# A mixture-of-experts kernel: seven pairs and two singles last, from row buffers of their own, results read back in three groups, row numbers loaded eight at once

**Profile.** One profiled execution on the slowest core, in us unless ns is written; L12 is line 12 of the kernel. 1 busy time (PEld: TensorE's weight loads), 2 busy tenths in 40 slices (PEclk: granted clock), 3 DMA queues, 4 the chain that ended last, 5 costly groups with the idle time before them and its releaser, 6 DMA issues.

```text
span 396.9 us, 12286 instructions
## 1 busy us (share of the span) xinstructions
PE 319.6 (81%) x4430; PEld 260.0 (66%) x4430; DVE 275.9 (70%) x759; ACT 232.3 (59%) x478; POOL 197.9 (50%) x275
## 2 busy tenths in 40 slices
PE   7777978888778897873998987879799889989910
PEld 5555756567466665663877875759689768878910
DVE  5989997696976869775665785367556646445772
ACT  4686977484974749623537674346556646546710
POOL 6203056474754637575175747464435553634282
PEclk9999999898998969765589999699989998989975
DMA  7230304014050310101323222443644673323486
GB/s 259 102 118 21 134 2 167 22 43 141 10 181 7 111 36 13 42 29 34 56 49 61 55 55 70 120 100 73 205 130 134 220 197 101 94 49 53 134 324 220
DMA packets 47722, 39.45 MB, mean 99 GB/s; under 512 B 32550, under 2 KB 39084, under 8 KB 47664
## 3 DMA queue, kind: packets, MB, share of 16 engines
q1 hardware_dynamic: 42480, 28.62, 25.0%
q0 software_dynamic: 4320, 8.47, 6.7%
q10 hardware_dynamic: 864, 1.57, 1.1%
HBM read 15.16 MB, written 12.21 MB: 69 GB/s over the span
## 4 chain that ended last, share of the span: by engine, by line
PE 40%; DVE 22%; ACT 11%; another core or an unknown queue 10%; issue 10%; DMA 4%; POOL 1%; SPq 1%; DVEq 0%; ACTq 0%; POOLq 0%
PE bank L1294 5%; DVE Pm L942 4%; PE scores L1278 4%; PE bank L1262 3%; PE bank L1419 3%; PE bank L1421 3%; PE scores L1421 3%; PE bank L1420 3%; PE scores L1419 3%; PE bank L1441 3%; PE scores L1420 3%; DVE stats L866 3%; PE bank L1439 2%; DVE Vexp L914 2%
## 5 line engine op out<-in xcount | busy, mean ns | idle before, releaser
L639 POOL DMA_INDIRECT by_token<-y_sb,row_meta x71 | 75.4, 1062 | 82.1 <-ACT y_sb L811 68.2
L1183 DVE SCALAR_TENSOR_TENSOR hid<-scores,silu 128x512 f32<-128x512 f32 x71 | 47.9, 689 | 60.1 <-ACT silu L820 21.1
L551 POOL DMA_INDIRECT by_expert<-token_rows,rows_to x64 | 64.0, 1000 | 47.1 <-PE bank L1294 20.1
L1278 PE MATMUL scores<-qT,Kexp 32*128 32x128 f32 (+1 forms) x1024 | 44.9, 297 | 24.0 <-DVE Pm L942 19.5
L1278 PEld LDWEIGHTS scores<-qT,Kexp 32*128 32x128 f32 x1024 | 38.3, 203 | 34.7 <-DVE Pm L942 26.7
L820 ACT ACTIVATE silu<-bank 128x512 f32<-128x512 f32 x71 | 41.0, 598 | 30.4 <-PE bank L1421 14.3
L827 ACT ACTIVATE hid_hi<-hid 128x512 f16<-128x512 f32 x71 | 44.2, 629 | 24.1 <-DVE hid L1183 15.9
L1189 DVE TENSOR_TENSOR Kexp<-hid,hid_hi 128x512 f16<-128x512 f32 x71 | 50.1, 721 | 9.1 <-ACT hid_hi L827 3.5
L1441 PE MATMUL bank<-w_hi,Kexp 128*128 x248 | 44.5, 222 | 2.3 <-issue 2.3
L1439 PE MATMUL bank<-w_hi,hid_hi 128*128 x248 | 44.8, 222 | 1.5 <-issue 0.9
L1294 PE MATMUL bank<-Pm,Vexp 128*32 128x64 f32 (+1 forms) x1024 | 39.4, 287 | 7.2 <-issue 5.7
(11 more groups left out here) (305 smaller groups left out, 729.1 us busy)
## 6 DMA issues: line engine op xcount, KB each, us to landing
w_raw<-in_w_pack_dram SPq DMA_DIRECT2D x8, 768.0 KB
x_all<-in_x_tok_dram SPq DMA_DIRECT2D x8, 256.0 KB
cT<-in_ctx_t_dram SPq DMA_DIRECT2D x8, 256.0 KB
out_dram<-x_all ACTq DMA_DIRECT2D x6, 256.0 KB
by_expert<-pad_row SPq DMA_DIRECT2D x9, 130.0 KB
by_token<-y_sb,row_meta POOLq DMA_INDIRECT x71
by_expert<-token_rows,rows_to POOLq DMA_INDIRECT x64
token_rows<-by_token SPq DMA_DIRECT2D x2, 512.0 KB
```

What stands on the lines that cost most here:

```text
L551: pool.indirect_dma_start(by_expert, bass.IndirectOffsetOnAxis(ap=rows_to[u % 2][:, s, b:b + 1], axis=0), token_rows[u % 2][:, b, s, :], N ...
L639: pool.indirect_dma_start(by_token, bass.IndirectOffsetOnAxis(ap=row_number[:, i % METAS, s, 1:2], axis=0), y_sb[:, k, s, :], None, bounds ...
L1183: dve.scalar_tensor_tensor(hid[:, slot, :], bank[2 + slot], 1.0 / WSCALE, silu[:, slot, :], ALU.mult, ALU.mult).then_inc(hid_done, 1)
L1278: ins = pe.matmul(scores4[:, r, j * SPAN + at:j * SPAN + at + n], Kexp[par][rows, c, 2 * j:2 * j + 2, :], qT[par][rows, c * CH:c * CH + n] ...
```

**Timings so far.**

| | before |
|---|---|
| median of the timed runs | 395.65 us |
| time of the profiled execution | 398.69 us |
| its span | 396.9 us |
| TensorE busy | 319.6 us (81%) |
| VectorE, ScalarE, GpSimd busy | 275.9, 232.3, 197.9 us |
| mean granted TensorE clock | 0.895 |
| readback of unit 6, unit 7: issue to landing | 4.6, 5.7 us |
| issue of the readback of unit 7, after that of unit 6 | 0.42 us |
| the two stores of SyncE to the output, 256 KB each | issued from 393.01 us on |

**Computes.**

```python
# x, ctx: (32, 128, 128) float32; 16 heads; 8 experts, each token goes to the two with the highest bids
q, k, v = layernorm(x) @ Wq + bq, ctx @ Wk + bk, ctx @ Wv + bv
# linear attention by heads over (elu(q)+1, elu(k)+1, v), causal, divided by cumsum(elu(q)+1)
x = x + attention(q, k, v) @ Wo + bo
h = layernorm(x)
bids = sigmoid(h @ conf_w.T + conf_b) * wealth
top_bids, selected = top_k(bids, 2)
combine = sum(one_hot(selected, 8) * softmax(top_bids)[..., None], axis=2)
expert_out[e] = (silu(h @ gate_w[e].T) * (h @ up_w[e].T)) @ down_w[e].T
x = x + einsum('ebsh,bse->bsh', expert_out, combine)
```

**Patch.** Seven pairs and two singles now stand last instead of three pairs and one single, and seven singles stand before them instead of eight. These nine tiles get row buffers and meta buffers of their own, in memory that the first stage has left, so their loads wait for no buffer. The table of rows is read eight numbers at a time. The weights of singles are loaded behind every tile from tile 16 on, where it was behind two of three from tile 17 on. The results are read back in three groups and the last unit: units 0 to 3 when tiles 0 to 30 are stored, units 4 and 5 when 0 to 34 are, unit 6 when 0 to 36 are, unit 7 when all are. For each group VectorE computes whether a later tile holds a row of the group's units; if one does, the group waits for all tiles. The readback buffer of unit 6 is other memory than w_hi now.

```diff
     LATER_PAIRS = PAIRS - FULL
-    LAST_PAIRS = 3
+    LAST_PAIRS = 7
+    LAST_SINGLES = 2
     FIRST_PAIRS = PAIRS - LAST_PAIRS
-    LAST = FIRST_PAIRS + SINGLES - 1
-    EARLY = FULL_UNITS
+    FIRST_SINGLES = SINGLES - LAST_SINGLES
+    LAST = FIRST_PAIRS + FIRST_SINGLES
+    LASTS = LAST_PAIRS + LAST_SINGLES
+    GROUPS = ((LAST, 4), (TILES - LAST_SINGLES - 3, 6), (TILES - LAST_SINGLES - 1, 7))
     SEGS = 2 * E
...
         row_number = row_meta[:].rearrange("p m s c -> p (m s c)").bitcast(U32).rearrange("p (m s c) -> p m s c", m=METAS, s=TB)
+        last_meta = sb("last_meta", [P, LASTS, TB, 2])
+        last_number = last_meta[:].rearrange("p m s c -> p (m s c)").bitcast(U32).rearrange("p (m s c) -> p m s c", m=LASTS, s=TB)
         xgT = sb("xgT", [P, 4, 2, TT], F16)
+
+        def last_rows_of(flat, n):
+            return [flat[:, j * TT:(j + 1) * TT].bitcast(F16).rearrange("p (h t) -> p h t", h=2) for j in range(n)]
+
+        last_xgT = (last_rows_of(xhat[:].rearrange("p b d -> p (b d)"), 2) + last_rows_of(xT[:], 2)
+                    + last_rows_of(kT[:], 2) + last_rows_of(Z[:], 2) + last_rows_of(zinv[:], 1))
+        assert len(last_xgT) == LASTS
         silu = sb("silu", [P, 2, HC * TT])
...
                   + [back_of(rows[:].rearrange("p b s r -> p (b s r)")[:, 0:BACK]) for rows in token_rows]
-                  + [back_of(w[:, 0:2 * BACK].bitcast(F32)) for w in (w_hi, w_lo)])
-        assert len(y_back) == UNITS and EARLY == 6
+                  + [back_of(zser_oT[:].rearrange("p i t -> p (i t)")), back_of(w_hi[:, 0:2 * BACK].bitcast(F32))])
+        assert len(y_back) == UNITS
...
-            return i - FIRST_PAIRS if i < LAST else SINGLES - 1
+            return i - FIRST_PAIRS if i < LAST else i - PAIRS
...
-            return FIRST_PAIRS + j if j < SINGLES - 1 else TILES - 1
+            return FIRST_PAIRS + j if j < FIRST_SINGLES else PAIRS + j
+
+        def meta_of(i):
+
+            return row_meta[:, i % METAS] if i < LAST else last_meta[:, i - LAST]
+
+        def stored_by(i, k):
+
+            return 16 * sum(size(j) for j in range(k, i, 4))
...
-            return q if size(i) == TB else blocks(i) % 2
+            return (blocks(i) + q) % 2
...
-            return 16 * sum(size(j) for j in range(i % 4, i, 4))
+            return stored_by(i, i % 4)
...
                     sp.dma_start(by_expert[bass.ds(at, TT), :].rearrange("(s p) r -> p s r", s=TB), pad_rows).then_inc(padded, 16)
+
+            AT_ONCE = 8
+            rows_held = []
+
+            def row_of(i):
+
+                if i % AT_ONCE == 0:
+                    _, held = nc.values_load_multi_w_load_instructions(
+                        row_at[0:1, bass.ds(i, AT_ONCE)], engines=(mybir.EngineType.SP,), min_val=0, max_val=E * REGION,
+                        skip_runtime_bounds_check_because="the tables hold rows of the experts' regions")
+                    rows_held[:] = held
+                return rows_held[i % AT_ONCE]
...
                         sp.wait_ge(rows, 16 * NB * TOP // 2)
-                at = sp.value_load(row_at[0:1, bass.ds(i, 1)], min_val=0, max_val=E * REGION)
+                at = row_of(i)
                 if at_least(i, 4):
...
-            def load_step(i, k):
-                load_tile(i, k)
-                for j in range(SINGLES):
-                    if i == SINGLE_AT + 3 * j // 2:
-                        load_single(j)
-
-            tiles(sp, load_step)
-
+            def load_last(j):
+
+                i = LAST + j
+                at = row_of(i)
+                sp.dma_start_transpose(last_xgT[j][:, :, 0:size(i) * P], by_expert_halves[bass.ds(at, size(i) * P), 0:2 * D]).then_inc(last_loaded[j], 16)
+                sp.dma_start(last_meta[:, j, 0:size(i)], by_expert[bass.ds(at, size(i) * P), D:D + 2].rearrange("(s p) r -> p s r", s=size(i))).then_inc(last_loaded[j], 16)
+
+            for i in range(LAST):
+                load_tile(i, i % 4)
+                if 0 <= i - SINGLE_AT < SINGLES:
+                    load_single(i - SINGLE_AT)
+            for j in range(LASTS):
+                load_last(j)
             sp.wait_ge(last_table, LAST_TABLE)
-            stored_to = [sp.value_load(early_at[0:1, k:k + 1], min_val=stored_before(LAST + k), max_val=stored_before(TILES + k)) for k in range(4)]
+            stored_to = [[sp.value_load(early_at[0:1, 4 * g + k:4 * g + k + 1], min_val=stored_by(cut, k), max_val=stored_by(TILES, k))
+                          for k in range(4)] for g, (cut, _) in enumerate(GROUPS)]
+            u = 0
+            for g, (cut, under) in enumerate(GROUPS):
+                for k in range(4):
+                    sp.wait_ge(y_stored[k], stored_to[g][k])
+                while u < under:
+                    sp.dma_start(y_back[u], back[u]).then_inc(y_loaded[u], 16)
+                    u = u + 1
             for k in range(4):
-                sp.wait_ge(y_stored[k], stored_to[k])
-            for u in range(EARLY):
-                sp.dma_start(y_back[u], back[u]).then_inc(y_loaded[u], 16)
-            for k in range(4):
-                sp.wait_ge(y_stored[k], stored_before(TILES + k))
-            for u in range(EARLY, UNITS):
-                sp.dma_start(y_back[u], back[u]).then_inc(y_loaded[u], 16)
-            for u in range(EARLY, UNITS):
+                sp.wait_ge(y_stored[k], stored_by(TILES, k))
+            sp.dma_start(y_back[u], back[u]).then_inc(y_loaded[u], 16)
+            assert u == UNITS - 1
+            for u in (UNITS - 2, UNITS - 1):
                 sp.wait_ge(out_done, DVE_OUTS.index(u) + 1)
...
                 for s in range(size(i)):
-                    pool.indirect_dma_start(by_token, bass.IndirectOffsetOnAxis(ap=row_number[:, i % METAS, s, 1:2], axis=0),
+                    number = row_number[:, i % METAS, s, 1:2] if i < LAST else last_number[:, i - LAST, s, 1:2]
+                    pool.indirect_dma_start(by_token, bass.IndirectOffsetOnAxis(ap=number, axis=0),
                                             y_sb[:, k, s, :], None, bounds_check=NT * TOP - 1,
...
-            def last_tiles():
-
-                each_last = [1, TILES - LAST, E]
-                rows = last_row[:].unsqueeze(2).to_broadcast(each_last)
+            N = len(GROUPS)
+            each_last = [1, N, LASTS, E]
+
+            def last_inside():
+
+                rows = last_row[:].unsqueeze(2).to_broadcast([1, LASTS, E])
                 last_entry(dve.tensor_copy(last_row[:], row_at[:, LAST:TILES]))
-                last_entry(dve.tensor_tensor(last_from[:], rows, region[0:1, :].unsqueeze(1).to_broadcast(each_last), ALU.is_ge))
-                last_entry(dve.tensor_tensor(last_under[:], rows, early_to[:].unsqueeze(1).to_broadcast(each_last), ALU.is_lt))
-                last_entry(dve.tensor_tensor(last_from[:], last_from[:], last_under[:], ALU.mult))
-                last_entry(dve.tensor_reduce(last_holds[:], last_from[:].rearrange("p t e -> p (t e)"), AX_X, ALU.max))
-                last_entry(dve.tensor_scalar(early_at[:], last_counts[:], last_holds[:], float(stored_before(LAST)), ALU.mult, ALU.add))
+                dve.wait_ge(early_counts, N)
+                last_entry(dve.tensor_tensor(last_from[:], rows, region[0:1, :].unsqueeze(1).to_broadcast([1, LASTS, E]), ALU.is_ge))
+                last_entry(dve.tensor_tensor(last_under[:], last_row[:].unsqueeze(1).unsqueeze(3).to_broadcast(each_last),
+                                             early_to[:].unsqueeze(2).to_broadcast(each_last), ALU.is_lt))
+                last_entry(dve.tensor_tensor(last_under[:], last_under[:], last_from[:].unsqueeze(1).to_broadcast(each_last), ALU.mult))
+
+            def last_waits():
+
+                last_entry(dve.tensor_reduce(last_in[:], last_under[:], AX_X, ALU.max))
+                for g, (cut, _) in enumerate(GROUPS):
+                    last_entry(dve.tensor_reduce(holds[:, g:g + 1], last_in[:, g, cut - LAST:LASTS], AX_X, ALU.max))
+                dve.wait_ge(early_made, 8 * N)
+                last_entry(dve.tensor_tensor(more_counts[:], more_counts[:], holds[:].unsqueeze(2).to_broadcast([1, N, 4]), ALU.mult))
+                last_entry(dve.tensor_tensor(early_at[:].rearrange("p (g k) -> p g k", g=N), more_counts[:], least_counts[:], ALU.add))
                 assert n_last[0] == LAST_TABLE, n_last[0]
-                assert all(stored_before(LAST + k) == stored_before(LAST) for k in range(4))
...
                 if i == 18:
-                    last_tiles()
+                    last_inside()
+                if i == 19:
+                    last_waits()
...
                 ps = tail_bank(u)[:, 64:64 + UB * E]
+                if any(u == under for _, under in GROUPS):
+                    pe.matmul(tail_bank(u)[:, 96:96 + E], ones_b[:], before[:], start=True, stop=True, skip_group_check=True)
                 pe.matmul(ps, earlier[:], chosen[:].rearrange("p b e -> p (b e)"), start=True, stop=False, skip_group_check=True)
```

(70 more changed lines are left out.)

**After the run.** Change in run time: +1.1%.

The kernel after takes 398.48 us, the median of 10 runs (396.63 to 402.06); the kernel before took 395.76 us in the same session (10 runs, 390.85 to 398.52). The ratio is 1.0112, with a 95% interval of 1.006 to 1.0164: slower by about 1%, where 1.7% faster was forecast. All ratios here are taken from the faster executions alone and leave out those in a slower state, while the medians are of all executions, so a ratio isn't the quotient of two medians (1.0069 for these two).

The account below looks back on a forecast made before the run. TensorE was taken as busy most of the time, stopping where rows are late. Savings of 3 (waits less weights) + 1.5 + 1.3 = 5.8 us, plus 1 us from the clock, gave 395.65 - 6.8 = 388.9 us; range 383 to 394.5 us.

Parts of the forecast that it names:

- 4 us of waits for rows removed: Expert stage, singles: TensorE's waits of 3.80 and 2.25 us were for late rows; about 4 of 6.05 us would go.
- 1 us given back to the weights: Expert stage: loading weights of singles behind every tile instead of two of three would cost 1 us.
- 2.8 us won at the end: After the last pair: reading back unit 7 alone saves 1.5 us, one fewer scatter behind that pair 1.3 us.
- 1 us from the clock: TensorE's clock would fall less after shorter stops, saving 1 us.
- Row numbers take 0.78 us of SyncE's 2.59 us a tile.: SyncE's issue per tile: loading eight row numbers at once removes most of the 0.78 us at seven tiles in eight.
- The groups might wait for all tiles.: Read-back: a row of units 0 to 3 in the last nine tiles adds 10.5 us, some 399 us; slower: chance 0.07.

**Why the prediction was wrong.**

The forecast was 388.9 us, from 4 us of waits for rows removed, 1 us given back to the weights, 2.8 us won at the end and 1 us from the clock. Measured was a ratio of 1.0112 to the kernel before.

**The cause of the measured loss is the new order of the tiles, whose cost the forecast put at nothing.** With three pairs and one single put back to the end and the rest as changed, the ratio is 1.0009 (0.9949 to 1.0069) and the median 392.90 us; with the order as changed and only the weights of the singles spaced as before it is 1.0084 (1.0029 to 1.014) and 398.29 us in the same session. The read-back points, which were put back with the order, aren't the cause: with the new order and without the early read-back of units 0 to 3 the kernel took 399.77 us.

In the traces the loss is seen behind the first 48 blocks. A hidden product is what VectorE forms once for each of the 71 blocks. The 23 blocks left in either order go from first to last hidden product in 52.6 to 54.5 us (four traces) with the new order and in 48.6 to 50.9 us (three traces) with the old: 3.8 us more on the mean (53.7 against 49.9). Two further kernels with the new order, with instructions added and with the column numbers loaded earlier, took 57.5 and 53.1 us. The granted clock isn't the reason: in that stretch it was 0.96 to 1.00 with the new order and 0.93 to 1.00 with the old. From the last hidden product to the end of the core 1.3 us come back, so 2.5 us are left. This count is weaker than the times: from the first to the last of the 71 the four traces took 174.5 to 180.1 us and the three 171.9 to 176.2 us. With one single last instead of two the ratio was 1.0028, with three pairs last instead of seven 1.0023; whether the whole order costs more than each half isn't settled.

Of the 3.8 us, two places are found.
- Ahead of the seven last pairs TensorE stands for 1.5 us while it loads eight column numbers into registers. With the loading moved ahead of the singles, the step between the two hidden products there fell from 4.00 to 2.35 us. This is shown. The load of eight took 2.02 us, 0.25 us each, and begins at an odd place of the table; with one single last it begins at an even place and took 0.60 us. The Trainium skill (Runtime: NRT & Kernel Launch, Instruction fetch mechanics) gives about 200 ns a register for such loads out of HBM. This table lies in SBUF, and the trace has no single figure: 0.25 us each here, 0.09 us each for nine numbers elsewhere in the stage.
- The last two steps between hidden products took 6.7 to 8.0 us in four traces, and 4.1 us in each of the three with the old order, 3.1 us more on the mean. Two dependent singles may explain a part: the second product of a single needs an activation, a product, a copy and a subtraction first (0.60 + 0.69 + 0.63 + 0.69 = 2.6 us), and TensorE waited 0.6 to 1.1 us for that in three of the four traces. The rest is TensorE working slowly, without a named wait: VectorE sat idle for 3.5 us in the longest case, and TensorE was busy for 2.1 of them, in bursts. Why stays open. It isn't the fetch of its instructions, since 128 instructions more ahead of it left VectorE's 3.5 us at the same product; it isn't the DMA load alone, which in the old order was as high (0.92) at the last two steps with TensorE busy throughout; and it also appears with one single last.

**Step by step.**
- "Row numbers take 0.78 us of SyncE's 2.59 us a tile." Right: a tile takes 1.94 us where SyncE runs freely, and 0.13 us of the gap is left.
- "So about 4 us of waits of TensorE go." Wrong, and this is the step that failed first. I read 3.80 and 2.25 us without a named end as waits for rows, because they stood where SyncE was busy. With rows issued faster such waits stayed, at 2.60 and 2.68 us, and the row of the first last tile was issued at 333.6 us and used at 343.5 us. In the 3.80 us of the kernel before it was VectorE that was idle, while TensorE was busy for 2.24 of them; none of the waits that the trace names for TensorE in the singles ended with a load of rows. What a single does wait for is its own chain on ScalarE and VectorE: the waits on `hid_lo` made 3.7 us in the seven singles. The stretch from the first to the 49th hidden product shows no gain clear of its spread either: 126.0 and 123.3 us before, 121.0 to 126.8 us in seven traces of changed kernels.
- "Dense weight loads take 1 us back." No such cost is seen: with the weights loaded as before, the ratio stays at 1.0084.
- "The end gets 2.8 us shorter", 1.5 us because unit 7 alone is read back last and 1.3 us because one fewer scatter stands behind the last pair. The size came out on VectorE and SyncE: from the last hidden product to the end of the last add 14.4 to 14.8 us instead of 17.6 to 18.1 us, 3.3 us less. The reason was right only for the 1.3 us: the last scatter is issued 4.6 to 4.8 us behind the last hidden product instead of 5.9 us. The 1.5 us for the grouping are not what was gained: with unit 7 alone but the old order the stretch stays at 17.8 us, and with units 6 and 7 together and the new order it is 14.8 us. From the last scatter to the read-back of unit 7 it takes 2.7 to 3.1 us with the new order and 4.5 to 5.5 us with the old. And the gain stands against the longer steps just ahead of it: from the third-last hidden product to the end of the last add both orders take about 22 us (21.1 to 22.5 and 21.7 to 22.1 us).
- The end of the kernel got only about 1.3 us of those 3.3 us. GpSimd's closing drain, the queue operation with which the engine ends, is through 6.5 to 6.6 us behind its last add in every trace, and it is issued only after the last scatters and the adds of units 4 and 5. In the old order it was through 0.8 to 1.4 us ahead of SyncE; in the new one it sets the end, 1.7 to 2.4 us after SyncE is done. The room for a gain at the end was the distance to the second-latest engine, and I hadn't looked at it.
- "The groups might wait for all tiles." They don't: units 0 to 3 are read back from 359.9 us on.
- "1 us from the clock." The profiled executions give no base for it: the mean granted clock was 0.895 and 0.891 in two traces of the kernel before and 0.907 and 0.896 in two of the kernel after, and it goes from 0.873 to 0.913 between executions of the kernel after alone.

**What to carry to other kernels.**

Before a transfer at the end is shortened, look up when every other engine is through, its closing drain included: the gain is capped by the next one (here 0.8 to 1.4 us, plus what the same change takes off that engine). When a stretch gets shorter, look at the one ahead of it, and take the supposed cause out alone: here the end was as short without the grouping that was to shorten it. A wait whose end the profile doesn't name isn't evidence for the queue that happens to be late beside it; look for the engine that is idle and the operation that it needs. An order of tiles is a cost to be priced from the trace like any other.

**What the runs showed of the hardware.**

- TensorE's loads of column numbers from SBUF into registers took 0.25 us a number where they began at an odd place of the table (eight numbers in 1.97 to 2.02 us, four in 1.02 us), and less elsewhere: eight in 0.60 us, four in 0.34 us, nine in 0.85 us.
- VectorE's adds took 1.64 to 2.07 us instead of 0.69 us while GpSimd added beside it (1.29 to 1.71 us each). VectorE had no pause from 378.7 to 391.2 us in the kernel after, so these four slow adds were on its chain; before, VectorE waited for unit 6 anyway and only one add was slow. The Trainium skill (SBUF — State Buffer, SBUF: two separate sides) says that the two engines share one pair of ports as an exclusive lock and not as a split of bandwidth. The trace agrees in the main: the first slow add took 2.07 us, near its own 0.69 us and the 1.29 us of the GpSimd add beside it. The three after it took 1.64 to 1.75 us, as long as one add of GpSimd at that time and less than the two times alone (0.69 + 1.26 = 1.95 us).
- The start of the expert stage differs between executions by more than the change: the first hidden product came at 198.4 to 206.1 us in eleven traces. It goes with the clock at the start: the mean granted clock of TensorE from 10 to 20 us was 1.00 in four of them, with that product at 198.4 to 200.7 us, and 0.71 to 0.83 in the seven others, with 201.4 to 206.1 us. In the kernel after, TensorE had been busy 0.77 of 2 us from 6 us on and the clock was at its lower level from 16 to 18 us (0.50, the 1.2 of 2.4 GHz); in the kernel before it had been busy all of those 2 us and the clock stayed at 1.00. What made the clock fall isn't shown: in the second trace of the kernel after TensorE was busy 0.78 of 2 us from 8 us on, and the clock stayed at 1.00.
- GpSimd's closing drain lasts 7.8 to 8.2 us from its issue, 6.5 to 6.6 us from the end of its last add, in all eleven traces.
